# Attention weighting on four row groups of the array: latents without padding, one PSUM bank per batch, set between two halves of an output step

## The chip, the cores and the metric

The kernel runs on one core of a Trainium2 chip. The metric is the device time of one execution in microseconds (us). Three executions of the kernel before took 1252.66, 1255.67 and 1258.81 us; the median is 1255.67. Times inside the kernel come from one execution recorded by the hardware profiler, whose span from first to last instruction is 1253.6 us. Engines: TensorE (PE in the rows; PEld is its weight load), VectorE (DVE), ScalarE (ACT), GpSimd (POOL) and SyncE (SP), which here only issues DMAs.

## The reference

128 sequences of 32 tokens and 512 features go through a latent attention with 32 heads, and the result is added to the input; a feed-forward part with low-rank adapters and 4-bit weights follows. What matters here is the attention:

```python
scores = jnp.einsum('bhqd,bhkd->bhqk', query, key_s) * scaling
attn = jax.nn.softmax(scores, axis=-1)
out = jnp.einsum('bhqk,bhkd->bhqd', attn, v)
out = out.transpose(0, 2, 1, 3).reshape(b, s, NH * VD)
return out @ w_o
```

The keys and values are products of a latent of 64 numbers per token. The kernel has folded those weights into the query projection and the output projection in an earlier stage, so that the probabilities are multiplied with the latents themselves, and the 64 numbers per head that come out go through one folded output weight.

## The kernel before

The function `attend` works through 4096 tokens in 16 chunks of 256 tokens (CT), each chunk in two halves of 16 heads (hf 0 and 1). A chunk and a half make a unit u = 2c + hf; there are 32. 256 tokens are two tiles (tl) of 128, and a tile holds four batches (b) of 32 tokens. For a unit TensorE does four things:

- `queries` (Q): 16 outputs of 128x256, each the sum of five matmuls, into four PSUM banks (k modulo 4, so every bank is written twice). VectorE takes the even ones (`rope`, two multiplications into rot_a and rot_b), ScalarE the odd ones (`nope`, into heads). The fifth output (k = 4) goes into the bank of the first and waits for the rope of the first (`rope_scaled`). GpSimd adds rot_a and rot_b (`add`), and SyncE then sends rot into heads with eight DMAs (`place`).
- `scores` (S): 16 matmuls of 128 rows and 32 columns of the array; they wait for the eight DMAs of `place`.
- `weigh` (W): probabilities times latents. The 32 keys of a batch lie on 32 partitions; the stationary operand is kc_pad, in which the latents of one batch stand beside zeros in the other 96 rows, so each of 16 matmuls uses 128 rows and 64 columns. The result of all four bank stages overwrites the banks of the queries, in the order of tokens: two batches a bank.
- `output` (O): for each tile tl 24 matmuls of 512 columns (c_hi and c_lo times n_hi and n_lo).

Fp32 matmuls (S and W) appear in the records twice each, so 16 matmuls give 32 records.

Between S and W of a unit lies the softmax: VectorE's `shift` (transpose, maximum, subtraction), ScalarE's `exps`, VectorE's `normalise` (sum, reciprocal, product, transpose into probs). After W, `weighed_hi` on ScalarE copies a bank into c_hi rounded, and `weighed_lo` on VectorE writes the rest into c_lo; then O can start. `residual` adds x to the finished output of a chunk, and SyncE stores it.

The order on each engine is written out by hand. With v for a unit, TensorE's is Q(v+1), O(v-1, tile 1), W(v), S(v+1), O(v, tile 0). VectorE does rope(v+1), normalise(v), the residual once a chunk, weighed_lo(v), shift(v+1). The engines meet by semaphores alone. Each engine runs its queue in order, so VectorE starts an operation only after those written ahead of it.

Of the kernel before, what the change touches and what calls it, by code (L numbers as in the profile page):

```python
# [15 lines left out]
F32 = mybir.dt.float32  # L16
# [3 lines left out]
ALU = mybir.AluOpType  # L20
# [3 lines left out]
P = 128  # L24
# [539 lines left out]
def attend(nc, t, w, scratch, f):  # L564
# [4 lines left out]
    with ExitStack() as ctx:  # L569
# [6 lines left out]
        kc_pad = sb("kc_pad", [P, CTL, BT, KVR])  # L576
# [14 lines left out]
        banks = [ps(f"bank{i}", [P, 2, CT]) for i in range(4)]  # L591
        weighed = lambda k: banks[k][:, :, :].rearrange("p b (j s) -> p b j s", s=S)
# [5 lines left out]
        kc_zero = sem("kc_zero")  # L598
# [31 lines left out]
        def _(sp):  # L630
# [23 lines left out]
            def load_latents(c, first):  # L654
                cols = bass.ds(c * CT, CT)
                if first:
                    sp.wait_ge(kc_zero, 1)
                else:
                    sp.wait_ge(c_bank, 8 * c)
# [16 lines left out]
            def store(c):  # L676
                sp.wait_ge(x_added, c + 1)
                sp.dma_start(x_slice(scratch["x1"], c), x_out[:, :, :]).then_inc(x_stored, 16)
# [54 lines left out]
        def _(pe):  # L733
            def queries(c, hf, first):
# [5 lines left out]
                for k in range(8):  # L740
                    g = k // 2
                    if k < 4:
                        if not first:
                            pe.wait_ge(c_lo_done, 4 * (u - 2) + k + 1)
# [4 lines left out]
                    for m in range(2):  # L749
# [4 lines left out]
                        out = banks[k % 4][:, m, :]  # L754
# [25 lines left out]
            def weigh(c, hf, last_queries):  # L780
# [3 lines left out]
                if hf == 0:  # L784
                    pe.wait_ge(kc_loaded, 64 * (c + 1))
# [11 lines left out]
            def output(c, hf, tl, first):  # L797
                u = 2 * c + hf
                if hf == 0 and tl == 0 and not first:
                    pe.wait_ge(x_added, c)  # L800
                pe.wait_ge(c_hi_done, 4 * u + 2 * tl + 2)
                pe.wait_ge(c_lo_done, 4 * u + 2 * tl + 2)
                toks = slice(tl * P, (tl + 1) * P)
                for j in range(HH // 2):
# [4 lines left out]
                mm.then_inc(out_done, 1)  # L809
# [6 lines left out]
            output(0, 0, 0, True)  # L816
            with pe.Fori(1, NC) as c:
                queries(c, 0, False)
                output(c - 1, 0, 1, False)
                weigh(c - 1, 1, False)  # L820
                scores(c, 0, False)
                output(c - 1, 1, 0, False)
                queries(c, 1, False)
                output(c - 1, 1, 1, False)
                weigh(c, 0, False)
                scores(c, 1, False)
                output(c, 0, 0, False)
            output(NC - 1, 0, 1, False)
            weigh(NC - 1, 1, True)
            output(NC - 1, 1, 0, False)  # L830
            output(NC - 1, 1, 1, False)

        @block.scalar
        def _(act):
# [7 lines left out]
            def nope(c, hf, first):  # L842
# [3 lines left out]
                for g in range(4):  # L846
                    act.wait_ge(q_bank, 8 * u + 2 * g + 2)
                    bank = banks[(2 * g + 1) % 4]
                    nc.scalar.activation(heads[0:64, 4 * g:4 * g + 3:2, :], bank[0:64, :, :], ACT.Copy)  # L849
                    nc.scalar.activation(heads[64:128, 4 * g + 1:4 * g + 4:2, :], bank[64:128, :, :], ACT.Copy)\  # L850
# [640 lines left out]
```

## Time and profile before

| what | value |
|---|---|
| median of three executions | 1255.67 us |
| the profiled execution, span | 1253.6 us |
| TensorE busy | 1190.0 us, 95% |
| VectorE busy | 688.2 us, 55% |
| ScalarE busy | 444.6 us, 35% |
| GpSimd busy | 237.7 us, 19% |
| granted TensorE clock, mean | 0.971 |

For the profiled execution the page gives its span and no time beside it; the span lies 2.1 us under the median of the three executions and within their spread. The attention loop fills most of the span (some 180 to 1045 us). In the page's first part the share of an engine says how full it is over the whole program; what bounds a stage is read from the timeline of that stage.

### The profile page before, as it was taken

The page shows a single profiled execution, that of the slowest core. Times are in us where ns is not written, and L with a number is a line of the kernel's source. Part 1 is how long each engine was busy: PE and PEld are TensorE (multiplying, and loading weights), DVE is VectorE, ACT ScalarE, POOL GpSimd, SP SyncE. Part 2 cuts the span into 40 slices and gives each one's busy share as a digit, 9 for nine tenths or more (in the row PEclk, how much of TensorE's full clock was granted, in tenths as well). Part 3 has the DMA queues.
Part 4 walks back from the last instruction along what each step waited for, and adds up shares of the span by engine and source line. Part 5 has one row for each costly group of instructions (what it writes and reads, how often), then busy time and mean ns, then how long its engine had stood idle before and what let it go on. Part 6 is the DMA issues. An engine that isn't in the chain of part 4 may idle for free. (4 is left out here: it accounts for less than half of the span.)

```text
span 1253.6 us, 24809 instructions
## 1 busy us (share of the span) xinstructions
PE 1190.0 (95%) x8128; PEld 962.7 (77%) x8128; DVE 688.2 (55%) x1077; ACT 444.6 (35%) x930; POOL 237.7 (19%) x401
## 2 busy tenths in 40 slices
PE   6999965999999999999999999999999995799998
PEld 5888845778888788887888877888878873577776
DVE  2555524565666666566655656656666566423333
ACT  4778733332332323333233323333233222122221
POOL 2121102111221112221112211122111212022220
PEclk9999968999999999999999999999999997889999
DMA  7776522322213232132321232212232125135443
GB/s 202 226 206 208 175 59 52 86 49 82 75 44 100 53 86 75 44 89 64 86 75 44 78 74 82 79 44 75 67 87 74 46 78 153 37 101 146 145 128 116
DMA packets 102598, 118.80 MB, mean 95 GB/s; under 512 B 23323, under 2 KB 71970, under 8 KB 102438
## 3 DMA queue, kind: packets, MB, share of 16 engines
q1 hardware_dynamic: 93030, 101.78, 29.7%
q10 hardware_dynamic: 9536, 16.65, 4.6%
q8 instruction: 14, 0.23, 0.1%
q14 instruction: 18, 0.15, 0.0%
HBM read 60.71 MB, written 24.12 MB: 68 GB/s over the span
## 5 line engine op out<-in xcount | busy, mean ns | idle before, releaser
L897 POOL TENSOR_TENSOR rot<-rot_a,rot_b 128x512 f32<-128x512 f32 x128 | 165.8, 1296 | 668.3 <-DVE rot_b L925 668.3
L806 PE MATMUL o_ps<-n_hi,c_hi 128*128 128x512 f32 x512 | 205.4, 401 | 0.0
L808 PE MATMUL o_ps<-n_hi,c_lo 128*128 128x512 f32 x512 | 201.9, 394 | 0.0
L807 PE MATMUL o_ps<-n_lo,c_hi 128*128 128x512 f32 x512 | 201.9, 394 | 0.0
L925 DVE TENSOR_TENSOR rot_a<-bank,tab 128x512 f32<-128x512 f32 x128 | 88.5, 691 | 197.9 <-PE bank L760 197.9
L756 PE MATMUL bank<-q_split,w_hi 128*128 128x256 f32 x512 | 145.8, 285 | 9.3 <-DVE q_split L913 9.3
L849 ACT ACTIVATE heads<-bank 64x512 f32<-64x512 f32 x128 | 75.8, 592 | 209.1 <-PE bank L760 209.1
L859 ACT ACTIVATE c_hi<-bank 128x512 fp32r<-128x512 f32 x128 | 76.5, 597 | 200.7 <-PE bank L793 200.7
L757 PE MATMUL bank<-q_split,w_lo 128*128 128x256 f32 x512 | 145.4, 284 | 0.0
L758 PE MATMUL bank<-q_split,w_hi 128*128 128x256 f32 x512 | 145.3, 284 | 0.0
L759 PE MATMUL bank<-q_split,w 128*128 128x256 f32 x512 | 145.3, 284 | 0.0
L760 PE MATMUL bank<-q_split,w 128*128 128x256 f32 x512 | 145.3, 284 | 0.0
L962 DVE TENSOR_TENSOR c_lo<-bank,c_hi 128x512 fp32r<-128x512 f32 x128 | 88.5, 692 | 71.7 <-ACT c_hi L859 71.7
L793 PE MATMUL bank<-probs,kc_pad 128*64 128x256 f32 x1024 | 119.0, 386 | 4.2 <-DVE probs L954 4.2
L806 PEld LDWEIGHTS o_ps<-n_hi,c_hi 128*128 128x128 f32 x512 | 96.5, 188 | 32.9 <-issue 12.8
L808 PEld LDWEIGHTS o_ps<-n_hi,c_lo 128*128 128x128 f32 x512 | 96.4, 188 | 22.6
L807 PEld LDWEIGHTS o_ps<-n_lo,c_hi 128*128 128x128 f32 x512 | 96.5, 188 | 19.8
L793 PEld LDWEIGHTS bank<-probs,kc_pad 128*64 128x64 f32 x1024 | 71.3, 138 | 49.0 <-issue 12.7
L756 PEld LDWEIGHTS bank<-q_split,w_hi 128*128 128x128 f32 x512 | 98.8, 193 | 13.2 <-ACT q_split L840 11.0
L757 PEld LDWEIGHTS bank<-q_split,w_lo 128*128 128x128 f32 x512 | 98.8, 193 | 1.2
L759 PEld LDWEIGHTS bank<-q_split,w 128*128 128x128 f32 x512 | 98.7, 193 | 0.0
L758 PEld LDWEIGHTS bank<-q_split,w_hi 128*128 128x128 f32 x512 | 98.7, 193 | 0.0
(147 smaller groups left out, 1949.7 us busy)
## 6 DMA issues: line engine op xcount, KB each, us to landing
heads<-rot SPq DMA_DIRECT2D x256, 128.0 KB, 2.5
x_in<-in_x SPq DMA_DIRECT2D x16, 512.0 KB, 6.0
wo<-in_L_attn_w_o SPq DMA_DIRECT2D x8, 1024.0 KB, 5.6
x_res<-in_x SPq DMA_DIRECT2D x16, 512.0 KB, 4.3
s_x<-x_out SPq DMA_DIRECT2D x16, 512.0 KB, 3.2
out<-y ACTq DMA_DIRECT2D x32, 256.0 KB, 3.3
x<-s_x ACTq DMA_DIRECT2D x28, 256.0 KB, 3.1
b_rows<-s_lora_bf SPq DMA_DIRECT2D x100, 32.0 KB, 2.0
```

The costliest lines, as they stand in the source:

```text
L756: pe.matmul(out, w["w0_hi"][:, cols], q_split[:, 0, :], start=True, stop=False)
L757: pe.matmul(out, w["w0_lo"][:, cols], q_split[:, 0, :], start=False, stop=False)
L758: pe.matmul(out, w["w0_hi"][:, cols], q_split[:, 1, :], start=False, stop=False)
L759: pe.matmul(out, w["w1"][:, cols], q_split[:, 2, :], start=False, stop=False)
L760: mm = pe.matmul(out, w["w1"][:, cols], q_split[:, 3, :], start=False, stop=True)
L793: mm = pe.matmul(weighed(k)[64 * e:64 * e + 64, m, :, :], kc_pad[:, tl, b, :], probs[:, tl, e, :], start=True, stop=True)
L806: pe.matmul(o_ps[:, tl, :], c_hi[:, j, toks], w["n_hi"][:, n, :], start=(n == 0), stop=False)
L807: pe.matmul(o_ps[:, tl, :], c_hi[:, j, toks], w["n_lo"][:, n, :], start=False, stop=False)
L808: mm = pe.matmul(o_ps[:, tl, :], c_lo[:, j, toks], w["n_hi"][:, n, :], start=False, stop=(n == 15))
L897: nc.gpsimd.tensor_tensor(rot[:, :, g, :], rot_a[g % 2][:, :, :], rot_b[g % 2][:, :, :], ALU.add).then_inc(rope_added, 1)
L925: ins = nc.vector.tensor_tensor(dst[:, :, :], src, tab[:, m, :, :], ALU.mult)
L962: nc.vector.tensor_tensor(view(c_lo), weighed(k), view(c_hi).bitcast(F32), ALU.subtract).then_inc(c_lo_done, 1)
```

## The change

The latents lie unpadded: `latents` has a batch's 32 keys on that batch's 32 partitions, loaded by one DMA instead of four, and the memset of the padding goes. The 16 matmuls of `weigh` use 32 rows and 64 columns each, four row groups one after another, and batch b writes its own bank b. Since a tile now touches all four banks, ScalarE and VectorE take the result in two pieces of 128x1024 instead of four of 128x512, and the second piece of ScalarE waits for the first of VectorE and for the output step that still reads c_hi.

The order changes too. On TensorE the output step O(v-1, tile 1) is cut in two halves of 12 matmuls, W(v) stands between them, and S(v+1) follows the second half. On VectorE `normalise` stands right behind `shift`, ahead of the next `rope`; the residual is two additions of one tile each, the first between `normalise` and the `rope` of hf = 1, the second behind `weighed_lo`; the split of the next queries moves from inside `shift` to behind a rope.

```diff
-        kc_pad = sb("kc_pad", [P, CTL, BT, KVR])
+        latents = sb("latents", [P, CTL, KVR])
...
-        banks = [ps(f"bank{i}", [P, 2, CT]) for i in range(4)]
-        weighed = lambda k: banks[k][:, :, :].rearrange("p b (j s) -> p b j s", s=S)
+        bank = ps("bank", [P, 4, 2, CT])
+        weighed = bank[:, :, :, :].rearrange("p b t (j s) -> p b t j s", s=S)
...
-                for b in range(BT):
-                    src = scratch["kc"][cols, :].rearrange("(n p) r -> p n r", p=P)[b * S:(b + 1) * S, :, :]
-                    sp.dma_start(kc_pad[b * S:(b + 1) * S, :, b, :], src).then_inc(kc_loaded, 16)
+                sp.dma_start(latents[:, :, :], scratch["kc"][cols, :].rearrange("(n p) r -> p n r", p=P))\
+                    .then_inc(kc_loaded, 16)
...
-                for k in range(4):
-                    for m in range(2):
-                        tl, b = divmod(2 * k + m, BT)
+                for tl in range(CTL):
+                    for b in range(BT):
+                        rows = slice(b * S, (b + 1) * S)
                         for e in range(2):
-                            mm = pe.matmul(weighed(k)[64 * e:64 * e + 64, m, :, :], kc_pad[:, tl, b, :],
-                                           probs[:, tl, e, :], start=True, stop=True)
-                    mm.then_inc(c_bank, 1)
+                            mm = pe.matmul(weighed[64 * e:64 * e + 64, b, tl, :, :], latents[rows, tl, :],
+                                           probs[rows, tl, e, :], start=True, stop=True)
+                mm.then_inc(c_bank, 1)
...
-            def weighed_hi(c, hf):
+            def weighed_hi(c, hf, first=False):
 
                 u = 2 * c + hf
-                for k in range(4):
-                    act.wait_ge(c_bank, 4 * u + k + 1)
-                    dst = c_hi[:, :, 64 * k:64 * k + 64].rearrange("p j (b s) -> p b j s", b=2)
-                    nc.scalar.activation(dst, weighed(k), ACT.Copy).then_inc(c_hi_done, 1)
+                for tl in range(CTL):
+                    if tl == 0:
+                        act.wait_ge(c_bank, u + 1)
+                    else:
+                        if not first:
+                            act.wait_ge(out_done, 2 * u)
+                        act.wait_ge(c_lo_done, 2 * u + 1)
+                    dst = c_hi[:, :, tl * P:(tl + 1) * P].rearrange("p j (b s) -> p b j s", s=S)
+                    nc.scalar.activation(dst, weighed[:, :, tl, :, :], ACT.Copy).then_inc(c_hi_done, 1)
...
-            def chunk(c, first_residual, last=False):
+            def chunk(c, first, last=False):
+
+                normalise(c - 1, 1, False)
                 rope(c, 0, False)
-                normalise(c - 1, 1, False)
                 weighed_lo(c - 1, 1)
                 shift(c, 0)
+                normalise(c, 0, False)
+                residual(c - 1, 0, first)
                 rope(c, 1, False)
-                normalise(c, 0, False)
-                residual(c - 1, first_residual)
+                if not last:
+                    split_q(c + 1)
                 weighed_lo(c, 0)
-                shift(c, 1, not last)
+                residual(c - 1, 1, first)
+                shift(c, 1)
```

TensorE's order in `attend` before, from the end of an output step to the start of the next (L793 is W, L776 is S, L806 to L808 are O; REGISTER_ALU and ISA rows prepare waits):

```order
L806 MATMUL o_ps<-n_hi,c_hi 128x512
L807 MATMUL o_ps<-n_lo,c_hi 128x512
L808 MATMUL o_ps<-n_hi,c_lo 128x512
L783 REGISTER_ALU
L787 ISA
L793 MATMUL bank<-probs,kc_pad 64x256 x16
L767 ISA
L768 REGISTER_ALU
L769 ISA
L776 MATMUL s_ps<-heads,keys 32x256 x16
L801 ISA
L806 MATMUL o_ps<-n_hi,c_hi 128x512
```

And of the changed kernel at the same place (L789 is W, L772 is S, L804 to L806 are O):

```order
L804 MATMUL o_ps<-n_hi,c_hi 128x512
L805 MATMUL o_ps<-n_lo,c_hi 128x512
L806 MATMUL o_ps<-n_hi,c_lo 128x512
L789 MATMUL bank<-probs,latents 64x256 x16
L804 MATMUL o_ps<-n_hi,c_hi 128x512
L805 MATMUL o_ps<-n_lo,c_hi 128x512
L806 MATMUL o_ps<-n_hi,c_lo 128x512
...
L806 MATMUL o_ps<-n_hi,c_lo 128x512
L772 MATMUL s_ps<-heads,keys 32x256 x16
L804 MATMUL o_ps<-n_hi,c_hi 128x512
```

The last 12 matmuls of the output step have moved from ahead of W to between W and S; from the end of Q to S TensorE has the same matmuls as before.

VectorE's order before, from the last rope of a chunk's second half to the next shift (L925 is rope, L946 to L954 normalise, L970 the residual, L962 weighed_lo, L934 the first step of shift):

```order
L925 TENSOR_TENSOR rot_a<-bank,tab 128x512 [waits rope_added,q_bank]
L925 TENSOR_TENSOR rot_b<-bank,tab 128x512
L946 TENSOR_REDUCE den<-soft 128x32 [waits exped]
L948 RECIPROCAL rden<-den 128x32 [waits den_done]
L950 TENSOR_TENSOR soft<-soft,rden 128x1024 [waits rden_done]
L954 STREAM_TRANSPOSE probs<-soft 128x1024 [waits c_bank,normed]
L970 TENSOR_TENSOR x_out<-o_ps,x_res 128x1024 [waits x_loaded,out_done]
L962 TENSOR_TENSOR c_lo<-bank,c_hi 128x2x8x32 [waits c_hi_done] x4
L934 STREAM_TRANSPOSE soft<-s_ps 128x1024 [waits scored]
```

And of the changed kernel, from the shift of the first half (L946 to L951) to the first ropes of the second half (L956 to L964 are normalise, L981 the residual of tile 0, L937 rope):

```order
L946 STREAM_TRANSPOSE soft<-s_ps 128x1024 [waits scored]
L949 TENSOR_REDUCE mx<-soft 128x32 [waits scores_turned]
L951 TENSOR_TENSOR soft<-soft,mx 128x1024 [waits max_done]
L956 TENSOR_REDUCE den<-soft 128x32 [waits exped]
L958 RECIPROCAL rden<-den 128x32 [waits den_done]
L960 TENSOR_TENSOR soft<-soft,rden 128x1024 [waits rden_done]
L964 STREAM_TRANSPOSE probs<-soft 128x1024 [waits c_bank,normed]
L981 TENSOR_TENSOR x_out<-o_ps,x_res 128x512 [waits x_loaded,out_done]
L937 TENSOR_TENSOR rot_a<-bank,tab 128x512 [waits rope_added,q_bank]
L937 TENSOR_TENSOR rot_b<-bank,tab 128x512
```

Before, the rope rows stood ahead of normalise; now the first rope of a unit stands behind the whole softmax of the unit before it, and in every second unit behind a residual as well.

## Rows read from the trace of the kernel before

**Rows 1.** The page's first part, TensorE, VectorE and others over the span.

```profile
PE 1190.0 (95%) x8128; PEld 962.7 (77%) x8128; DVE 688.2 (55%) x1077; ACT 444.6 (35%) x930; POOL 237.7 (19%) x401
```

**Rows 2.** Timeline of TensorE over one unit: start, length, engine, line, names.

```profile
505.85 0.28 PE L760 MATMUL bank<-q_split,w 128*128 128x256 f32 x1
505.97 0.39 PE L806 MATMUL o_ps<-n_hi,c_hi 128*128 128x512 f32 x1
...
511.64 3.67 PE L793 MATMUL bank<-probs,kc_pad 128*64 128x256 f32 x32
515.24 1.93 PE L776 MATMUL s_ps<-heads,keys 128*32 128x256 f32 x32
517.11 0.50 PE L806 MATMUL o_ps<-n_hi,c_hi 128*128 128x512 f32 x1
...
522.78 0.28 PE L756 MATMUL bank<-q_split,w_hi 128*128 128x256 f32 x1
...
527.58 0.28 PE L756 MATMUL bank<-q_split,w_hi 128*128 128x256 f32 x1
...
549.19 0.28 PE L756 MATMUL bank<-q_split,w_hi 128*128 128x256 f32 x1
```

**Rows 3.** Timeline of VectorE, GpSimd and SyncE's queue there; last, landing times of L673.

```profile
505.06 0.69 DVE L925 TENSOR_TENSOR rot_a<-bank,tab 128x512 f32<-128x512 f32 x1 [1.11 <-PE bank L760]
505.67 0.68 DVE L925 TENSOR_TENSOR rot_b<-bank,tab 128x512 f32<-128x512 f32 x1
...
506.42 1.30 POOL L897 TENSOR_TENSOR rot<-rot_a,rot_b 128x512 f32<-128x512 f32 x1 [1.11 <-DVE rot_b L925]
...
507.75 5.25 SPq L673 DMA_DIRECT2D heads<-rot  x8
...
DMA to landing us min/median/max: 2.4/2.5/2.7
```

**Rows 4.** Timeline of TensorE in the first two units of the loop.

```profile
192.55 0.28 PE L760 MATMUL bank<-q_split,w 128*128 128x256 f32 x1
201.70 3.64 PE L776 MATMUL s_ps<-heads,keys 128*32 128x256 f32 x32 [8.87 <-DMA heads<-rot]
205.27 0.54 PE L756 MATMUL bank<-q_split,w_hi 128*128 128x256 f32 x1
...
210.41 0.38 PE L756 MATMUL bank<-q_split,w_hi 128*128 128x256 f32 x1
...
219.70 5.13 PE L793 MATMUL bank<-probs,kc_pad 128*64 128x256 f32 x32 [4.24 <-DVE probs L954]
224.76 1.93 PE L776 MATMUL s_ps<-heads,keys 128*32 128x256 f32 x32
```

**Rows 5.** Timeline of VectorE and ScalarE: the steps of the softmax.

```profile
506.26 1.21 DVE L946 TENSOR_REDUCE den<-soft 128x32 f32<-128x1024 f32 x1
509.25 1.25 DVE L954 STREAM_TRANSPOSE probs<-soft 128x1024 f32<-128x1024 f32 x1
...
517.24 1.25 DVE L934 STREAM_TRANSPOSE soft<-s_ps 128x1024 f32<-128x1024 f32 x1 [0.56 <-PE s_ps L776]
519.78 1.23 DVE L941 TENSOR_TENSOR soft<-soft,mx 128x1024 f32<-128x1024 f32 x1
521.04 1.06 ACT L863 ACTIVATE soft<-soft 128x1024 f32<-128x1024 f32 x1 [5.08 <-DVE soft L941]
```

**Rows 6.** The copies out of PSUM and the residual, groups and one row of the timeline.

```profile
L859 ACT ACTIVATE c_hi<-bank 128x512 fp32r<-128x512 f32 x128 | 76.5, 597 | 200.7 <-PE bank L793 200.7
L962 DVE TENSOR_TENSOR c_lo<-bank,c_hi 128x512 fp32r<-128x512 f32 x128 | 88.5, 692 | 71.7 <-ACT c_hi L859 71.7
538.33 1.22 DVE L970 TENSOR_TENSOR x_out<-o_ps,x_res 128x1024 f32<-128x1024 f32 x1 [1.53 <-PE o_ps L808]
```

**Rows 7.** Stretches: length, busy times by engine, granted clock (after POOL), DMA share, GB/s.

```profile
15.00:20.00 5.00, 2.65 (x19) 2.38 (x17) 2.20 (x9) 4.48 (x16) 1.83 (x8) 1.00 1.04 392
21.40:24.60 3.20, 3.19 (x16) 2.82 (x15) 2.19 (x6) 2.23 (x6) 0.60 (x4) 0.50 0.62 145
196.00:205.00 9.00, 3.30 (x32) 1.57 (x32) 0.00 (x0) 0.00 (x0) 0.00 (x0) 0.50 0.62 148
219.40:222.60 3.20, 2.90 (x14) 1.71 (x16) 0.50 (x2) 0.60 (x1) 0.00 (x0) 0.50 0.85 199
223.00:1048.00 825.00, 822.20 (x5938) 672.94 (x5934) 508.00 (x636) 260.09 (x428) 156.29 (x122) 1.00 0.26 69
```

**Rows 8.** Timeline of TensorE: its idle stretch ahead of a matmul early in the program.

```profile
20.31 0.91 PE L257 MATMUL turn_ps<-mix,x_in 128*128 128x128 f32 x6 [2.66 <-issue]
```

More of the change, by code:

```diff
@@ L655, in load_latents @@
                 cols = bass.ds(c * CT, CT)
[L656 to L659, printed above, removed]
-                for b in range(BT):
-                    src = scratch["kc"][cols, :].rearrange("(n p) r -> p n r", p=P)[b * S:(b + 1) * S, :, :]
-                    sp.dma_start(kc_pad[b * S:(b + 1) * S, :, b, :], src).then_inc(kc_loaded, 16)
+                if not first:
+                    sp.wait_ge(c_bank, 2 * c)
+                sp.dma_start(latents[:, :, :], scratch["kc"][cols, :].rearrange("(n p) r -> p n r", p=P))\
+                    .then_inc(kc_loaded, 16)
             def place(c, hf, first):
@@ L742, in queries @@
                     if k < 4:
-                        if not first:
-                            pe.wait_ge(c_lo_done, 4 * (u - 2) + k + 1)
+                        if k == 0 and not first:
+                            pe.wait_ge(c_lo_done, 2 * (u - 1))
                     elif k % 2 == 0:
@@ L808, in output @@
                     mm = pe.matmul(o_ps[:, tl, :], c_lo[:, j, toks], w["n_hi"][:, n, :], start=False, stop=(n == 15))
-                mm.then_inc(out_done, 1)
+                if pairs[-1] == HH // 2 - 1:
+                    mm.then_inc(out_done, 1)
+            every = range(HH // 2)
+            early, late = range(HH // 4), range(HH // 4, HH // 2)
             queries(0, 0, True)
@@ L815, in _, with chunk @@
             scores(0, 1, False)
-            output(0, 0, 0, True)
-            with pe.Fori(1, NC) as c:
+            output(0, 0, 0, every, True)
+            def chunk(c, first):
                 queries(c, 0, False)
-                output(c - 1, 0, 1, False)
+                output(c - 1, 0, 1, early, first)
                 weigh(c - 1, 1, False)
+                output(c - 1, 0, 1, late, first)
                 scores(c, 0, False)
-                output(c - 1, 1, 0, False)
+                output(c - 1, 1, 0, every, first)
                 queries(c, 1, False)
-                output(c - 1, 1, 1, False)
+                output(c - 1, 1, 1, early, first)
                 weigh(c, 0, False)
+                output(c - 1, 1, 1, late, first)
                 scores(c, 1, False)
-                output(c, 0, 0, False)
-            output(NC - 1, 0, 1, False)
+                output(c, 0, 0, every, False)
+            chunk(1, True)
+            with pe.Fori(2, NC) as c:
+                chunk(c, False)
+            output(NC - 1, 0, 1, early, False)
             weigh(NC - 1, 1, True)
-            output(NC - 1, 1, 0, False)
-            output(NC - 1, 1, 1, False)
+            output(NC - 1, 0, 1, late, False)
+            output(NC - 1, 1, 0, every, False)
+            output(NC - 1, 1, 1, every, False)
         @block.scalar
@@ L884, in _ @@
             chunk(NC - 1, True)
+            exps(NC - 1, 1)
             weighed_hi(NC - 1, 1)
@@ L888, in _ @@
         def _(pool):
-            nc.gpsimd.memset(kc_pad[:, :, :, :], 0.0).then_inc(kc_zero, 1)
             def add(c, hf, first):
@@ L928, in _, with shift @@
             sv = soft[:, :].rearrange("p (h k) -> p h k", k=S)
-            def shift(c, hf, split_next=False):
+            def shift(c, hf):
                 u = 2 * c + hf
@@ L958, in weighed_lo, with residual @@
                 u = 2 * c + hf
-                for k in range(4):
-                    dve.wait_ge(c_hi_done, 4 * u + k + 1)
-                    view = lambda a: a[:, :, 64 * k:64 * k + 64].rearrange("p j (b s) -> p b j s", b=2)
-                    nc.vector.tensor_tensor(view(c_lo), weighed(k), view(c_hi).bitcast(F32),
+                for tl in range(CTL):
+                    dve.wait_ge(c_hi_done, 2 * u + tl + 1)
+                    view = lambda a: a[:, :, tl * P:(tl + 1) * P].rearrange("p j (b s) -> p b j s", s=S)
+                    nc.vector.tensor_tensor(view(c_lo), weighed[:, :, tl, :, :], view(c_hi).bitcast(F32),
                                             ALU.subtract).then_inc(c_lo_done, 1)
-            def residual(c, first):
-                dve.wait_ge(out_done, 4 * c + 4)
+            def residual(c, tl, first):
+                dve.wait_ge(out_done, 4 * c + 3 + tl)
                 dve.wait_ge(x_loaded, 16 * (c + 1))
@@ L985, in _ @@
             shift(0, 0)
+            normalise(0, 0, True)
             rope(0, 1, False)
-            normalise(0, 0, True)
+            split_q(1)
             weighed_lo(0, 0)
-            shift(0, 1, True)
+            shift(0, 1)
             chunk(1, True)
@@ L995, in _ @@
             weighed_lo(NC - 1, 1)
-            residual(NC - 1, False)
+            residual(NC - 1, 0, False)
+            residual(NC - 1, 1, False)
 def ffn_weights(nc, t, f, scratch):
```

42 lines of the change are left out of this document (20 added, 22 removed).

## The prediction

> **What bounds the kernel now.** I read the page's shares first, then the stretches with their clock, then one unit of the attention loop in TensorE's timeline. TensorE is busy for 95% of the span [rows 1], and between 223 and 1048 us for 822.2 of 825.0 us at the full clock [rows 7]. One unit shows why: Q's last matmul starts at 505.85, O follows at 505.97, W at 511.64, S at 515.24, O at 517.11, the next Q at 522.78, and the Q after that at 549.19 [rows 2]. The reader is to see that no row there has an idle time. A unit takes 549.19 - 522.78 = 26.41 us, and it is the sum of TensorE's own work: W 3.60 (511.64 to 515.24), S 1.87, each O 5.67.
>
> A change that shortens TensorE's work therefore moves the end until something else is late. So I looked for what lies just under this chain. The closest is the way from Q to S. S needs the rope part of the queries in heads. VectorE's last rope step ends at 505.67 + 0.68 = 506.35, GpSimd adds from 506.42 to 507.72, SyncE issues eight DMAs from 507.75 to 513.00, about 0.65 us apart; the last one starts at about 513.00 - 0.61 = 512.39 and lands 2.5 us later, at 514.9 [rows 3]. S starts at 515.24. Measured from Q's last matmul (505.85), the data is there at 9.05 us and S starts at 9.39. The first unit shows the same way with no other work on TensorE: Q's last matmul at 192.55, S at 201.70 after 8.87 us of idle time that a landing ended [rows 4], so 9.15 us after Q. That is the earliest S in any unit, whatever W costs: before, TensorE has only 9.39 - 9.15 = 0.24 us to gain there.
>
> **The change part by part.**
>
> *W on row groups.* 16 matmuls in 3.60 us before. If the four row groups overlap as completely as one could wish, 3.60 / 4 = 0.90; if they overlap in pairs 1.80; if not at all 3.60. No row of before has a matmul on a lower row group, so these are the bounds. I take 0.9 to 1.2.
> The Trainium skill ("TensorE: Matmul & The Clock Gate", Part 3, measured speedup) gives 3.07 times for four row groups of 32; by that W would be an estimated 1.2 us. No run here shows it yet.
>
> *From Q to S.* TensorE now has O's first half 2.83 (5.67 / 2), W 0.9, O's second half 2.83, and one more change of shape. Q's last matmul to S would be 0.12 + 2.83 + 0.9 + 2.83 + 0.1 to 0.2 = 6.8 to 6.9 us. But S may not start before 9.15. The whole saving of 2.7 us a unit turns into a wait of some 2.2 us for the DMAs, and only 0.24 us is left. Any W up to about 3.1 us gives the same S. Gain: 30 units (2 to 31) x 0.24 = 7.2 us.
>
> *Normalise ahead of rope.* This adds a wait. Behind normalise on VectorE's queue stand the ropes, and Q's fifth output (k = 4) waits for the first rope. Counted from S's start (515.24): shift starts at 2.00 (517.24) and its subtraction ends at 519.78 + 1.23, 5.77; exp from 521.04 to 522.10, 6.86; normalise takes 4.24 (506.26 to 509.25 + 1.25) where a register step stands ahead of its transpose, as at the start of a chunk, and by the other durations about 0.1 less elsewhere [rows 5]. So probs is written at 11.1 (hf = 0 next) or 11.0. The rope pair takes 505.06 to 506.35 = 1.29, overlapping the row ahead by 0.08 [rows 3]. First rope ready: 11.14 - 0.08 + 1.29 = 12.35 for even units. For odd units the residual of tile 0 stands between; 128x512 from PSUM took VectorE 0.69 [rows 6], 0.61 net of the overlap: 11.03 - 0.08 + 0.61 + 1.29 = 12.85. TensorE would start k = 4 at 527.58 - 515.24 = 12.34 [rows 2]. A rope that came late is seen once before, in unit 1, where the first rope was ready at 210.35: k = 4 started at 210.41, 5.14 after its Q instead of 4.80, with a first matmul of 0.38 instead of 0.28 [rows 4]. So with 0.06 for the semaphore and 0.1 for the restart, odd units lose about 0.65 to 0.7 and even ones 0.1 to 0.2. 15 x 0.7 + 15 x 0.17 = 13 us. What if these stalls hide? They could not, since S is measured from Q's end; they cost nothing only if VectorE's steps were shorter than now.
>
> *Two pieces instead of four after W.* 128x1024 costs ScalarE about 1.0 to 1.1 (exp of that size 1.06, rows 5) and VectorE 1.22, as the residual of that size [rows 6]. First piece: c_hi 0.43 after W's last matmul, c_lo ready 0.43 + 1.06 + 0.03 + 1.22 = 2.7 later. O(v, tile 0) comes more than 5 us after W, so it is covered. Second piece starts when O's second half is done (about 7.0 after Q's last) and ends near 9.4, with the second residual 10.0; shift is due at 9.15 + 2.0 = 11.15. Covered by 1.1 us, and W may be 0.9 us longer before that is used up. Cost 0.
>
> *The loads.* Three DMAs fewer a chunk and no memset: they are off every chain here (they stand behind `place` of hf = 0). 0.
>
> *Start and end of the loop, once each.* In unit 1 nothing stands between S(0) and Q(1), so Q's k = 4 must wait for the whole softmax: shift at 205.39 was 3.69 after S; the rope follows 10.25 later (2.00 to 12.35, less 0.1), at about 215.7 instead of 210.35. That is 5.3 us later, and S(1) comes 9.15 after Q instead of 224.76 - 215.18 = 9.58: net +4.9. Idle times of over 5 us now stand ahead of k = 4 and of S(1). Idle stretches of that size lowered the clock: after 8.87 us idle S took 3.57 (201.70 to 205.27) instead of 1.87, after 4.24 us W took 5.06 (219.70 to 224.76) instead of 3.60 [rows 4], at a granted clock of 0.50 [rows 7]. One such loss more than before: +1.5. At the end W falls by 2.7 with nothing but the softmax to wait for (11.1 against 1.87 + 5.67 + 2.83 = 10.4 after S, so 0.7 lost), and the last residual is 0.5 shorter: -2.5. Sum +4.
>
> *Sum without the clock:* -7.2 + 13 + 4 = +10 us, span 1263.5.
>
> **The clock.** Each unit now has TensorE idle for about 2.2 us ahead of S (3.6 - 0.9 - 0.24 - the change of shape), where before there was none in 825 us [rows 7]. The shortest idle stretch that the rows show ahead of a fall is 2.66 us at 20.31 [rows 8]: the clock was 1.00 from 15 to 20 and 0.50 from 21.4 to 24.6. Which side 2.2 us falls on, the trace does not say; it is nearer to 2.66 than to none. Bounds: no fall, 0; a fall in every unit, 31 x 1.5 = 46 us (price 1.46 to 1.70, from the two matmul groups above). I take every second unit: 15 x 1.5 = 22, less 4 where the loss hides under the wait of k = 4 (about 0.6 in half of them) = 18. The idle stretches come at a period that TensorE's clock control need not share, so a part of the units is more likely than all or none.
> The Trainium skill ("TensorE: Matmul & The Clock Gate", the part on HAM oscillation) says that a kernel whose bursts of matmuls are separated by waits keeps falling to the low clock. By it the falls recur in the loop; this trace agrees for its long idle stretches only (0.50 after 8.87 and 4.24 us).
>
> **The rivals.**
> 1. *Forecast: S waits for place, k = 4 waits for rope, and the clock falls in part of the units.* 1253.6 + 10 + 18 = 1282; with the 2.1 us by which the median of the runs lies over the profiled span, 1284. Own range 1272 to 1302. Chance 0.48.
> 2. *Same, but 2.2 us idle is too short for the clock.* 1263.5 + 2.1 = 1265.5, own range 1258 to 1270. For it: the shortest idle stretch with a fall was longer, 2.66 us. Chance 0.30.
> 3. *The row groups do not overlap.* W 3.6: O, W, O end at 9.6, S 0.2 later than before; the second c_lo, 2.7 us later, delays shift by 0.4 (even) and 1.1 (odd unit ahead), and k = 4 with it, which gives 0.2 + 0.4 + 0.75 = about 1.4 us a unit, 1253.6 + 30 x 1.4 + 4 + 2 = 1302. Clock stays. Against it: S, on quarters of the columns, takes 1.87 us for as many records as W's 3.60 on halves, so parts of the array do work side by side [rows 2]. Chance 0.08.
> 4. *Not slower.* The exchange on VectorE costs nothing, because its steps run shorter once GpSimd and the ropes no longer share their stretch: then -7.2, +4 and no falls, 1252 with the offset. It decides at 0.6 us of VectorE time a unit. Against it: the steps had these durations in the first unit too [rows 4, 5]. Chance 0.11.
> 5. *The whole saving arrives,* 2.7 us x 31 = 84, 1172. It would need `place` to land 2.5 us earlier, and nothing in the change touches it. Chance 0.03.
>
> **How the numbers follow.** What can be told from no change is about 0.5%, 6.3 us: 1249.4 to 1261.9. Faster: case 5 and a little of case 4, 0.05. Same: the rest of case 4 and a quarter of case 2, 0.17. Slower: 0.78. Predicted is case 1, 1284. The range takes case 2 whole and case 3's middle: 1256 to 1303; outside are case 5, most of case 4 and the far end of case 3.
>
> **What would show it.** In the changed profile: W's records in about 0.9 to 1.2 us; S about 9.15 us after Q's last matmul in every unit, with an idle stretch near 2.2 us that a heads<-rot landing ended; an idle stretch of about 0.6 us in the middle of odd Qs ended by rot_b; the granted clock under 1.00 between 230 and 1040 us. S earlier than 9.1 us after Q would break the main step; a clock of 1.00 throughout gives case 2; W near 3.6 us case 3.

## The result, and the profile after

The changed kernel takes 1285.39 us (median of four executions, 1282.97 to 1291.32), the kernel before 1256.07 in the same comparison. The ratio is 1.0245, with a 95% interval of 1.0213 to 1.0278: 2.5% slower. Predicted were 1284 us, with a range of 1256 to 1303. The profiled execution is the slowest of the four, with a span of 1289.2 us against 1253.6, so the traces differ by 35.6 us where the medians differ by 29.3.

The page of the changed kernel: the shares of the engines, the granted clock of TensorE in 40 slices (tenths), and the group of W.

```profile
PE 1152.9 (89%) x8128; PEld 924.2 (72%) x8128; DVE 676.5 (52%) x1029; ACT 435.5 (34%) x866; POOL 235.2 (18%) x400
PEclk9999967898999999999999999989999998889999
L789 PE MATMUL bank<-probs,latents 32*64 32x256 f32 x1024 | 35.8, 387 | 1.9 <-ACT heads L859 1.4 <-DVE probs L964 0.6
```

TensorE is busy for 37 us less than in [rows 1], and its share has fallen from 95% to 89%. W's group was busy for 119.0 us before (the page before, line 793) and is now for 35.8. That is 83 us, of which not all shows in the total, because other groups are busy for longer at a lower clock (S's for 89.5 us instead of 63.6). The work of W went, and the time did not.

TensorE's timeline over the same part of a unit as [rows 2] (L756 ends Q, L804 to L806 are O, L789 is W, L772 is S; what ended an idle time stands in brackets):

```profile
502.23 0.28 PE L756 MATMUL bank<-q_split,w 128*128 128x256 f32 x1
502.35 0.39 PE L804 MATMUL o_ps<-n_hi,c_hi 128*128 128x512 f32 x1
...
504.89 0.39 PE L806 MATMUL o_ps<-n_hi,c_lo 128*128 128x512 f32 x1
505.21 1.12 PE L789 MATMUL bank<-probs,latents 32*64 32x256 f32 x32
506.26 0.50 PE L804 MATMUL o_ps<-n_hi,c_hi 128*128 128x512 f32 x1
...
508.93 0.40 PE L806 MATMUL o_ps<-n_hi,c_lo 128*128 128x512 f32 x1
511.27 1.93 PE L772 MATMUL s_ps<-heads,keys 128*32 128x256 f32 x32 [1.95 <-DMA heads<-rot]
```

W takes 1.05 us (505.21 to 506.26) instead of 3.60. But S starts at 511.27, 9.04 us after Q's last matmul, where it was 9.39. Ahead of it TensorE has been idle for 1.95 us, and the release is a landing of place. SyncE's queue in that unit, and the landing times of its line in all units:

```profile
504.12 5.25 SPq L669 DMA_DIRECT2D heads<-rot  x8
...
DMA to landing us min/median/max: 2.4/2.5/3.7
```

These are the figures of [rows 3]: 1.89 us after Q the eight DMAs begin, they take 5.25 us to issue, and the last lands some 2.5 us after its start. Nothing on this way has moved. One unit stands apart: in unit 4 SyncE took 1.8 us to issue one of the eight, and S came 10.35 us after Q. In the other units of the loop it came 8.95 to 9.29 us after Q, with 1.84 to 2.19 us of idle time ahead of it.

The granted clock is the second difference. Stretches as in [rows 7], for the loop and for one of the low stretches in it. Then S in that stretch with the first matmul of the next Q, and the first matmul of Q behind the S at 511.27, where the clock stayed at 1.00:

```profile
230.00:1047.00 817.00, 751.42 (x5702) 608.50 (x5703) 479.31 (x566) 242.52 (x354) 152.57 (x119) 0.96 0.26 67
538.20:541.20 3.00, 3.00 (x29) 1.36 (x22) 0.29 (x1) 0.00 (x0) 0.00 (x0) 0.50 0.16 44
```

```profile
537.59 3.27 PE L772 MATMUL s_ps<-heads,keys 128*32 128x256 f32 x32 [2.07 <-DMA heads<-rot]
...
546.76 0.28 PE L752 MATMUL bank<-q_split,w_hi 128*128 128x256 f32 x1
```

```profile
518.82 0.28 PE L752 MATMUL bank<-q_split,w_hi 128*128 128x256 f32 x1
```

Before, the loop ran at 1.00 throughout. Now the clock is 0.96 in the mean, because it goes to 0.50 in 17 of the 30 units of the loop, each time at the idle stretch ahead of S or within 0.8 us behind it. S then takes up to 3.6 us instead of 1.9, and where the fall comes later, part of the loss lies in the output step. From S to Q it is 546.76 - 537.59 = 9.17 us with a fall and 518.82 - 511.27 = 7.55 without: a fall costs 1.6 us there.

From S of unit 1 to S of unit 31 the loop took 792.2 us before and takes 824.4 now. Summed over its 30 units, the traces divide these 32.2 us so:

| part of the unit | before, us each | now, us each | sum over 30 units |
|---|---|---|---|
| Q's last matmul to S | 9.39 | 9.17 | -6.8 |
| Q itself (80 matmuls) | 9.47 | 9.72 | +7.4 |
| S to the first matmul of Q | 7.54 | 8.59 | +31.5 |

The first row is W and the wait for place, the second the wait of k = 4 (the fifth of the eight pairs of outputs in Q, so it starts halfway through Q), the third the clock, for no wait stands between S and Q. Of the 31.5 us, 28.8 are the 17 falls at 1.69 each; the other 2.7 lie right behind S of unit 1, where a low stretch that began in the idle time ahead of that S goes on. The remaining 3.4 us are +7.0 ahead of S(1) and -3.6 behind S(31).

### The profile page after: what moved, and what is told of

It reads as the page before. It is cut to its first block and busy times, and to the rows that moved or that the text cites. A ratio compares the mean times of both kernels' runs of the same rounds, so it can differ in the third digit from the quotient of the medians.

```text
span 1289.2 us, 24427 instructions
## 1 busy us (share of the span) xinstructions
PE 1152.9 (89%) x8128; PEld 924.2 (72%) x8128; DVE 676.5 (52%) x1029; ACT 435.5 (34%) x866; POOL 235.2 (18%) x400
## 5 line engine op out<-in xcount | busy, mean ns | idle before, releaser
L804 PE MATMUL o_ps<-n_hi,c_hi 128*128 128x512 f32 x512 | 211.9, 414 | 0.0
L806 PE MATMUL o_ps<-n_hi,c_lo 128*128 128x512 f32 x512 | 202.9, 396 | 0.0
L972 DVE TENSOR_TENSOR c_lo<-bank,c_hi 128x1024 fp32r<-128x1024 f32 x64 | 78.4, 1224 | 171.5 <-ACT c_hi L873 171.5
L752 PE MATMUL bank<-q_split,w_hi 128*128 128x256 f32 x512 | 148.5, 290 | 18.0 <-DVE q_split L925 9.4
L772 PE MATMUL s_ps<-heads,keys 128*32 128x256 f32 x1024 | 89.5, 509 | 76.9 <-DMA heads<-rot 68.9
L754 PE MATMUL bank<-q_split,w_hi 128*128 128x256 f32 x512 | 146.0, 285 | 0.0
L756 PE MATMUL bank<-q_split,w 128*128 128x256 f32 x512 | 145.8, 285 | 0.0
L804 PEld LDWEIGHTS o_ps<-n_hi,c_hi 128*128 128x128 f32 x512 | 98.6, 193 | 50.6 <-issue 31.7
L772 PEld LDWEIGHTS s_ps<-heads,keys 128*32 128x32 f32 x1024 | 39.2, 136 | 118.3 <-DMA heads<-rot 70.2
L877 ACT ACTIVATE soft<-soft 128x1024 f32<-128x1024 f32 x32 | 33.9, 1061 | 249.8 <-DVE soft L951 249.8
L937 DVE TENSOR_TENSOR rot_a<-bank,tab 128x512 f32<-128x512 f32 x128 | 87.1, 681 | 59.3 <-PE bank L756 57.9
L752 PEld LDWEIGHTS bank<-q_split,w_hi 128*128 128x128 f32 x512 | 99.3, 194 | 24.8 <-DVE rot_b L937 11.2
L806 PEld LDWEIGHTS o_ps<-n_hi,c_lo 128*128 128x128 f32 x512 | 97.2, 190 | 23.0
L873 ACT ACTIVATE c_hi<-bank 128x1024 fp32r<-128x1024 f32 x64 | 65.6, 1025 | 138.9 <-PE bank L789 76.4
L756 PEld LDWEIGHTS bank<-q_split,w 128*128 128x128 f32 x512 | 99.3, 194 | 0.0
```

Source lines behind the costliest of these rows:

```text
L752: pe.matmul(out, w["w0_hi"][:, cols], q_split[:, 0, :], start=True, stop=False)
L754: pe.matmul(out, w["w0_hi"][:, cols], q_split[:, 1, :], start=False, stop=False)
L756: mm = pe.matmul(out, w["w1"][:, cols], q_split[:, 3, :], start=False, stop=True)
L772: mm = pe.matmul(s_ps[b * S:(b + 1) * S, tl, e, :], keys[:, e, tok], heads[:, e:HH:2, tok], start=True, stop=True)
L804: pe.matmul(o_ps[:, tl, :], c_hi[:, j, toks], w["n_hi"][:, n, :], start=(n == 0), stop=False)
L806: mm = pe.matmul(o_ps[:, tl, :], c_lo[:, j, toks], w["n_hi"][:, n, :], start=False, stop=(n == 15))
```

## The experiments

All times are of kernels run beside the kernel before (1251 to 1256 us in each comparison). "S after Q" is the mean distance from Q's last matmul to S in the loop.

**The idle stretch filled.** Nine matmuls into the scores' PSUM ahead of the wait for place:

```diff
+                if not first:
+                    for i in range(9):
+                        pe.matmul(s_ps[:, 0, :, :], w["n_hi"][:, 0, 0:P], w["n_hi"][:, 0, :], start=True, stop=True)
                 pe.wait_ge(rope_placed, 128 * (u + 1))
```

> The changed kernel with nine matmuls of 512 columns more in each unit after the first, put between the second half of the output step and S; they write into the scores' PSUM and S overwrites them, so the result is the reference's. They fill about 9 x 0.22 = 1.9 us of the wait of 1.9 to 2.1 us for the DMAs of place. Theory (the wait for place is there whatever stands in it, and the idle stretch lowers the clock in 18 units at about 1.4 us each): S stays 9.0 to 9.3 us after Q's last matmul, the granted clock stays 1.00 from unit 2 on, the span falls from 1289.2 by some 25 to about 1264, although TensorE does more. Rival (the falls have another cause, or cost nothing): 1285 to 1290, as now, or above it, since work is added.

Measured: 1266.21 us, ratio 1.0093 (1.0065 to 1.0122), span 1267.9. One unit, where S now stands behind the fill without idle time of note, and the loop's clock:

```profile
528.95 2.24 PE L769 MATMUL s_ps<-n_hi 128*128 128x512 f32 x9
531.27 1.93 PE L775 MATMUL s_ps<-heads,keys 128*32 128x256 f32 x32
```

```profile
240.00:1000.00 760.00, 751.45 (x5728) 621.30 (x5728) 461.45 (x546) 234.53 (x344) 147.41 (x115) 1.00 0.27 70
```

The clock stays at 1.00, and with 279 needless matmuls the kernel is faster than the change by 21 us of span, or 19 by the medians. S comes 9.25 us after Q, where the changed kernel has 9.17, so the fill did not touch the wait. S to Q falls by 28.4 us over the loop. This shows the price of the clock and that the idle stretch is its cause. The k = 4 wait, no longer hidden behind slow outputs, is larger here: 10.6 us over the loop.

**VectorE's order put back,** rope ahead of normalise:

```diff
-                normalise(c - 1, 1, False)
                 rope(c, 0, False)
+                normalise(c - 1, 1, False)
...
-                normalise(c, 0, False)
-                residual(c - 1, 0, first)
                 rope(c, 1, False)
+                normalise(c, 0, False)
+                residual(c - 1, 0, first)
```

> The changed kernel with VectorE's order of before: rope ahead of normalise, everywhere. Theory (in odd units k = 4 of Q waits about 0.5 us for the first rope, and Q(1) waits 5 us): those waits go. W then waits for probs and starts about 4.8 us after Q's last matmul instead of 3.0, which costs nothing, since S waits for place until 9.05 anyway. Idle time moves from ahead of S to ahead of W, 1.8 us of it. Gain 15 x 0.5 + 5 + one or two clock falls: about 1273 if falls go on as now, down to 1250 if the shorter idle stretch no longer lowers the clock. Rival (VectorE's order is not what delays k = 4, or the later W delays S and the copies): 1285 or more.

Measured: 1253.09 us (ten executions), ratio 0.9987 (0.9970 to 1.0003), span 1247.4: just under the lower end of what was expected, and no difference from the kernel before. Most of the idle time now stands ahead of W instead of ahead of S:

```profile
538.50 1.12 PE L789 MATMUL bank<-probs,latents 32*64 32x256 f32 x32 [1.84 <-DVE probs L964]
...
542.68 1.93 PE L772 MATMUL s_ps<-heads,keys 128*32 128x256 f32 x32
```

The waits inside Q are gone (it takes 9.47 us again), S comes 9.25 after Q, and the clock falls in 2 units instead of 17. VectorE's order thus cost the change two things, the k = 4 waits and the falls of the clock. Whether the falls stay away because the idle stretch lies elsewhere or because it is a little shorter (some 1.84 us instead of 1.98) is not shown: both changed together.

**W on row groups alone,** with the orders of before on TensorE and VectorE (as above, and the output step uncut):

```diff
-                output(c - 1, 0, 1, early, first)
+                output(c - 1, 0, 1, every, first)
                 weigh(c - 1, 1, False)
-                output(c - 1, 0, 1, late, first)
```

> W on row groups alone: the orders of TensorE and VectorE as before the change (the output step uncut ahead of W, rope ahead of normalise), W 1.05 us instead of 3.6. Theory (place bounds S at 9.05 after Q's last matmul): the unit is 26.41 - 0.3 = 26.1 us plus clock falls, for S has 2 us of idle ahead of it as now: about 1253.6 - 9 - 3 = 1242 without falls, 1265 with 18 of them. Rival (the saving of W arrives once the order is let alone): 1253.6 - 2.6 x 31 = 1173.

Measured: 1287.49 us, ratio 1.0250 (1.0209 to 1.0291), span 1286.6. The saving of W did not arrive here either, so it is not the changed order that eats it. The 1265 were too low: the clock fell in 22 units, and S to Q grew by 39.6 us in all. S of one unit, slowed behind its wait, and W of the next, which takes no longer than in the changed kernel:

```profile
530.08 3.27 PE L772 MATMUL s_ps<-heads,keys 128*32 128x256 f32 x32 [2.36 <-DMA heads<-rot]
...
554.50 1.12 PE L789 MATMUL bank<-probs,latents 32*64 32x256 f32 x32
```

**W padded again in the changed order,** 128 rows, four DMAs and the memset:

```diff
-                            mm = pe.matmul(weighed[64 * e:64 * e + 64, b, tl, :, :], latents[rows, tl, :],
-                                           probs[rows, tl, e, :], start=True, stop=True)
+                            mm = pe.matmul(weighed[64 * e:64 * e + 64, b, tl, :, :], kc_pad[:, tl, b, :],
+                                           probs[:, tl, e, :], start=True, stop=True)
```

> The changed kernel with W on 128 rows again: the latents padded with zeros as before (four DMAs a chunk, the memset), the orders and the copies as changed. W takes 3.6 us instead of 1.05 in each of 32 units, 82 us of TensorE's work more. Theory (S waits for place until 9.1 us after Q, so W's length is worth next to nothing, and its idle time costs clock): S comes about 9.6 after Q with no idle ahead of it, the clock stays at 1.00 in the loop, the copies and shift come up to 1 us later and k = 4 with them: 1290 to 1302 span, within 1% of the changed kernel. Rival (W's saving did arrive and something else ate it): 1289 + 82 = 1371.

Measured: 1300.73 us, ratio 1.0368 (1.0352 to 1.0385), span 1298.4. TensorE does 82 us more in 32 units, and the kernel takes 15 us more by the medians (9 by the spans, as the changed kernel's profiled execution was its slowest). So the changed order by itself, with W as it was, costs 3.7% against the kernel before. S comes 9.59 after Q without idle time, the clock is 1.00, and Q waits 1.0 us a unit for the rope, as rival 3 of the prediction had it (1302):

```profile
530.26 3.67 PE L792 MATMUL bank<-probs,kc_pad 128*64 128x256 f32 x32
536.85 1.93 PE L776 MATMUL s_ps<-heads,keys 128*32 128x256 f32 x32
550.09 0.39 PE L756 MATMUL bank<-q_split,w_hi 128*128 128x256 f32 x1 [0.75 <-DVE rot_b L942]
```

**Place on two queues:** in the changed kernel, four of the eight DMAs on ScalarE's queue; SyncE keeps the other four.

```diff
+            def place_half(c, hf):
+                act.wait_ge(rope_added, 4 * (2 * c + hf) + 4)
+                for h in range(4):
+                    row = (64 if h % 2 == 0 else 0) + HR
+                    act.dma_start(heads[row:row + HR, h:HH:4, :], rot[HR * h:HR * h + HR, 1, :, :])\
+                        .then_inc(rope_placed, 16)
```

> The changed kernel with four of the eight DMAs of place issued on ScalarE's queue (behind nope) instead of SyncE's; everything is still computed. Theory (S waits because eight DMAs are issued one after another at 0.65 us on one queue): the last DMA starts 2.6 us earlier and lands 6.4 us after Q's last matmul; S follows its own work at 7.0 with no idle, the clock stays at 1.00, and the unit is 9.5 + 7.0 + 7.5 = 24.0 us plus 0.5 in odd units: span about 1205. Rival (the DMAs are bound by their transfers, not by the issue, or ScalarE's issuing delays its copies): S stays at 9.0, 1280 to 1290.

Measured: 1287.08 us, ratio 1.0279 (1.0239 to 1.0319), span 1285.7. My theory missed. The issues do end earlier, but a DMA now takes 4.3 us to land instead of 2.5 (timeline of ScalarE's queue, landing times by queue):

```profile
581.04 3.54 ACTq L867 DMA_DIRECT2D heads<-rot  x4
```

```profile
heads<-rot SPq DMA_DIRECT2D x128, 128.0 KB, 4.3
heads<-rot ACTq DMA_DIRECT2D x128, 128.0 KB, 4.3
```

The last of the eight now starts 4.6 us after Q instead of 6.5. But in that unit the eight landings come between 583.45 and 588.39, on average 0.71 us apart (0.3 to 1.1), where on one queue they are 0.67 apart on average, and S is released no earlier. So something behind the issue limits them too, at some 128 KB in 0.7 us. The 0.65 us that the next two expectations give for it is a little low.

**Place in two steps** on one queue, groups 0 and 1 in the middle of Q:

```diff
-                sp.wait_ge(rope_added, 4 * u + 4)
+                for part in range(2):
+                    sp.wait_ge(rope_added, 4 * u + 2 + 2 * part)
...
+                            sp.dma_start(heads[row:row + HR, 8 * part + h:8 * part + 8:4, :],
+                                         rot[HR * h:HR * h + HR, x, 2 * part:2 * part + 2, :])\
```

> The changed kernel with place in two steps: the rope parts of groups 0 and 1 leave after their addition, in the middle of Q, with eight DMAs of 64 KB; those of groups 2 and 3 after Q with eight more. All on SyncE's queue, everything is computed. With two queues the landings kept 0.65 us apart, so the transfers bound place. Theory (half of the bytes are left after Q): the last landing comes at 1.9 + 8 x 0.45 + 1.9 = 7.4 us after Q's last matmul instead of 9.05, the idle stretch ahead of S shrinks to about 0.4 us and the clock stays: 1289 - 30 x 1.6 - 25 = about 1216 span. Rival (the number of DMAs counts, not their bytes, 0.65 us each): S stays at 9.0 to 9.2 and the span at 1285 to 1290.

Measured: 1293.35 us, ratio 1.0300 (1.0279 to 1.0321), span 1292.3. A second miss. A DMA of 64 KB takes as long to issue as one of 128 KB:

```profile
577.76 10.37 SPq L670 DMA_DIRECT2D heads<-rot  x16
```

16 DMAs in 10.37 us are 0.65 us each. S comes 9.73 us after Q, later than with eight, since the second eight queue behind the first.

**Both limits eased:** two steps, the second issued half by SyncE and half by ScalarE.

> The changed kernel with place in two steps, and the second step (groups 2 and 3) issued half by SyncE and half by ScalarE. With two queues alone the landings stayed 0.65 us apart at twice the issue rate; with two steps on one queue the issues stayed 0.64 us apart at half the bytes. Theory (one queue issues a DMA of this kind every 0.64 us, and 128 KB take 0.65 us to move, so either limit alone keeps place where it is): with both taken away the last landing comes at 1.9 + 2.6 + 1.8 = 6.3 us after Q's last matmul, S follows TensorE's own work at 7.0 with no idle, the clock stays at 1.00, the unit is 24.0 us plus 0.5 in odd ones: span about 1289 - 30 x 2.1 - 24 = 1202. Rival (a third limit, such as a fixed rate of these DMAs over all queues): S at 9 to 10, 1285 to 1295.

Measured: 1228.08 us, ratio 0.9819 (0.9795 to 0.9844), span 1224.0. S comes 7.28 us after Q instead of 9.17, and the clock stays at 1.00 in the loop. This is the changed kernel with nothing but place altered, and it is 1.8% (1.6 to 2.1) faster than the kernel before instead of 2.5% slower: with the wait shortened, a part of the saving arrives. The landings also tell the two limits apart. Where both queues issue, they come 0.3 to 0.36 us apart, half of what 128 KB took, so the time behind the issue goes with the size (bytes and elements of 1 KB alike, which these runs do not tell apart), and the issue time of one queue does not. They also land 2.1 to 2.2 us after their start, not 4.3:

```profile
heads<-rot SPq DMA_DIRECT2D x384, 64.0 KB, 2.1
heads<-rot ACTq DMA_DIRECT2D x128, 64.0 KB, 2.2
```

The span is 22 us above what I expected. SyncE's twelve DMAs still take 7.8 us, so the last landing is at 7.2, not 6.3. And Q waits 34 us for the rope over the loop, instead of 7. ScalarE starts its copy of W later, behind its DMAs and the split of the queries, so that the second c_lo and the residual end later and the shift starts at 536.40, 3.6 us after its S (532.83) instead of 2.0. Q's wait, then what led to it:

```profile
546.74 0.39 PE L754 MATMUL bank<-q_split,w_hi 128*128 128x256 f32 x1 [1.41 <-DVE rot_b L950]
```

```profile
527.50 2.84 ACTq L868 DMA_DIRECT2D heads<-rot  x4
530.54 0.72 ACT L851 ACTIVATE q_split<-q_in 128x256 fp32r<-128x256 f32 x2 [3.42 <-issue]
531.28 1.03 ACT L882 ACTIVATE c_hi<-bank 128x1024 fp32r<-128x1024 f32 x1
...
535.80 0.68 DVE L994 TENSOR_TENSOR x_out<-o_ps,x_res 128x512 f32<-128x512 f32 x1
536.40 1.24 DVE L959 STREAM_TRANSPOSE soft<-s_ps 128x1024 f32<-128x1024 f32 x1
```

**The wait filled with the kernel's own work.** Rope ahead of normalise as above, and the output steps cut anew (the same for hf = 1):

```diff
+            head, rest = range(5), range(5, HH // 2)
...
                 queries(c, 0, False)
+                output(c - 1, 0, 0, rest, first)
                 output(c - 1, 0, 1, early, first)
                 weigh(c - 1, 1, False)
                 output(c - 1, 0, 1, late, first)
                 scores(c, 0, False)
-                output(c - 1, 1, 0, every, first)
+                output(c - 1, 1, 0, head, first)
```

> A version meant to be faster: rope ahead of normalise, and the output steps cut so that TensorE's work fills the stretch from Q to S. O(v-1, tile 0) keeps 15 matmuls ahead of Q and puts 9 behind it, then 12 of tile 1, W, 12 of tile 1, S: 0.1 + 2.1 + 2.8 + 1.05 + 2.9 = 9.0 us from Q's last matmul to S, where place lands at 9.05 to 9.25. Behind S stand 15 matmuls, 3.6 us. Theory (the saving is real once the wait is filled): the unit is 9.5 + 9.2 + 1.9 + 3.7 = 24.2 us instead of 26.4, clock 1.00, no k = 4 wait; span 1253.6 - 2.2 x 30 = about 1187. Rival (the shorter way from S to the next Q makes the softmax or the copies late, which waits again): 1230 or more.

Measured: 1184.17 us, ratio 0.9448 (0.9432 to 0.9463), span 1181.2: 5.5% faster than the kernel before and 7.9% faster than the change. One unit of it, and the loop's stretch:

```profile
535.39 1.12 PE L789 MATMUL bank<-probs,latents 32*64 32x256 f32 x32
...
539.47 1.93 PE L772 MATMUL s_ps<-heads,keys 128*32 128x256 f32 x32
541.33 0.51 PE L804 MATMUL o_ps<-n_hi,c_hi 128*128 128x512 f32 x1
```

```profile
240.00:940.00 700.00, 698.62 (x5572) 580.38 (x5571) 465.38 (x550) 237.59 (x347) 150.17 (x116) 1.00 0.30 76
```

TensorE is busy for 698.6 of 700 us. S comes 9.20 us after Q, where place lands, and 21 output matmuls, W and 12 more fill the way. A unit takes 24.2 us.

**The same with place in two steps.**

> The cut order of the output steps together with place in two steps. Theory: TensorE's own work sets the unit (24.0 us) and S never waits, so this is the faster of the two by 30 x 0.1 to 0.2 = 3 to 6 us: about 1183. Rival (place was covered already, or the sixteen DMAs disturb the loads of the queries): the same as the cut order alone, or slower.

Measured: 1186.19 us, ratio 0.9449 (0.9432 to 0.9465), span 1181.5. No difference from the run before it: place is covered already.

**The cut order with W padded,** the edit of the padded run above on the fastest version.

> The cut order of the output steps, which ran at a span of 1181.2, with W on 128 rows and padded latents. The same edit cost 9 us of span in the changed kernel, where S waits for place. Theory (in the cut order TensorE never waits, so W's length counts in full): 2.55 us x 31 more, about 1260. Rival (the row groups are worth little and the cut order alone made the gain): below 1200.

Measured: 1260.98 us, ratio 1.0078 (1.0054 to 1.0102), span 1258.6. In this order the row groups are worth 77 us, in the changed kernel 15 (medians; 77 and 9 by the spans). It is one edit, and the order around it decides what it brings.

## Why the prediction was right

The time, the direction and the likeliest case came as forecast, and the main mechanism is the one that it named. Not every term had its size. By its steps, in spans:

- **S waits for place.** Forecast 9.15 us after Q's last matmul and 7.2 us gained over the loop; measured 9.17 and 6.8. The data lands a little earlier than the 9.15 that was read from the first unit, and S came before 9.1 in 16 of the 30 units; a landing of place ended the wait all the same, so this does not break the step. The filled kernel (S at 9.25 with no idle time), the padded one (82 us of work for 9 us of span) and the relieved place (S at 7.28) show that it is this wait and nothing about W.
- **W** was taken at 0.9 to 1.2 us; it is 1.05. The estimate from the Trainium skill ("TensorE: Matmul & The Clock Gate", Part 3, measured speedup), 1.2, was a little high: four row groups gave 3.60 / 1.05 = 3.4.
- **k = 4 waits for the rope.** The mechanism was right and the size a little large: 13 us forecast, less 4 that hide behind falls of the clock, so 9; measured 10.6 with the clock undisturbed (the filled kernel), and 7.4 in the changed kernel. In odd units with no fall ahead, k = 4 starts 5.30 to 5.33 us after Q's start instead of 4.80, and Q is 0.6 us longer, against 0.65 to 0.7 forecast; even units lose 0.1. Behind a fall that slows the output step alone nothing is left of it; behind one that slows S as well, which delays the softmax too, up to 0.6 us is, in odd units. That makes 3.2 us hidden, against 4. The rows below are of such a unit (11), where k = 4 comes 5.15 after Q's start.

VectorE's steps ahead of it, then TensorE, to be held against [rows 5] and the first of [rows 4]:

```profile
494.38 1.25 DVE L964 STREAM_TRANSPOSE probs<-soft 128x1024 f32<-128x1024 f32 x1
495.55 0.65 DVE L981 TENSOR_TENSOR x_out<-o_ps,x_res 128x512 f32<-128x512 f32 x1
496.12 0.67 DVE L937 TENSOR_TENSOR rot_a<-bank,tab 128x512 f32<-128x512 f32 x1
496.72 0.67 DVE L937 TENSOR_TENSOR rot_b<-bank,tab 128x512 f32<-128x512 f32 x1
```

```profile
497.45 0.39 PE L752 MATMUL bank<-q_split,w_hi 128*128 128x256 f32 x1 [0.20 <-DVE rot_b L937]
```

The residual took 0.65 us and its step in the chain 0.57, not 0.69 and 0.61.

- **The clock** was the term sized too small: 22 us forecast for the loop (15 falls at 1.5, before the 4 taken off above), 28.8 measured (17 falls at 1.69, 1.6 in most of them and 2.6 in unit 4, behind its idle stretch of 3.25 us). The price lies within the 1.46 to 1.70 that the rows gave, of which the lower end was taken. The number of falls was near by luck: "every second unit" was a choice between none and all that no row gave. Whether the clock would fall at all was a judgement too (0.48 against 0.30 for the case without), and the one row that bore on it, 2.66 us, spoke for the other case: here it fell behind 1.91 us. The run with the fill shows that it falls for this reason. The rule of the Trainium skill ("TensorE: Matmul & The Clock Gate", HAM oscillation) that bursts separated by waits keep falling to the low clock, which it tells of a kernel with longer waits, held for the changed kernel in 17 of 30 units. It did not for the kernel with rope first, whose idle stretches of 1.84 us left the clock at 1.00 but for two falls.
- **Start and end.** Forecast +6.4 and -2.5; measured +7.0, another 2.7 behind S(1) for the low clock there, and -3.6. The start shows the two waits that were named, k = 4 for the softmax and S for place (for the second the row says "issue", but the last landing of place came 0.09 us before S):

```profile
216.11 0.58 PE L752 MATMUL bank<-q_split,w_hi 128*128 128x256 f32 x1 [4.82 <-DVE rot_b L937]
...
231.79 3.64 PE L772 MATMUL s_ps<-heads,keys 128*32 128x256 f32 x32 [6.16 <-issue]
```

Summed, the forecast was +28 us of span, 1282; the profiled execution shows +35.6, 1289.2. The clock (7 too little) and the start (3 too little) account for that, with k = 4 and the end 1 to 2 us each the other way. That the median came within 2 us of the 1284 is partly luck. The profiled execution was the slowest of the four, at a mean clock of 0.944; the other three had 0.949 to 0.956 and spans of 1280.8 to 1285.4, which means less time at the low clock; their falls were not counted.

What I had wrong after the result is the nature of place. I took its bound for the issue rate of one queue, and two queues changed nothing. It has two limits of nearly the same size, the issue on a queue and what lies behind it, and only the run that eases both moved it.

## What to carry to other kernels

Before making TensorE's work shorter in a kernel that it fills, look for the next thing that lands just under it, and measure its distance from a fixed point (here 9.05 us against 9.39): that distance is all a shorter step can give, until the order puts other work there or the thing that lands is made earlier. The same edit was worth 15 us in one order and 77 in another. An idle stretch is not merely a saving that failed to come: two microseconds of it in each unit (62 us over the loop) cost nearly half as much again through the clock (28.8), and filling it with useless matmuls already paid.

## What the runs showed of the hardware

- An idle stretch of about 2 us in each unit of 27 us took the granted clock to 0.50 in 17 of 30 units (changed kernel, 1.84 to 2.19 us idle, once 3.25), and in 22 with 2.0 to 2.5 us, once 3.5 (row groups alone). With 2.0 to 2.3 us, once 2.7 (place on two queues), it fell in only 11, and with mostly 2.6 to 2.7 us (place in two steps) in 9, some of these behind 2.0 and 2.2 us or behind 3.5. Its length alone does not say how often the clock falls; where it lies in the unit, what stands beside it and how long the unit is may matter, and these runs do not tell them apart. That W stood ahead of it in all of these, and behind it in the kernel with two falls, is an observation and was not tested by itself.
- DMAs of 32 rows with elements of 1 KB took 0.65 us to issue on SyncE's queue with 128 KB and with 64 KB alike. Issued on two queues at once, they landed 0.7 us apart on average at 128 KB and 0.3 to 0.36 us at 64 KB.
- Matmuls of 32 rows and 64 columns on four row groups and two column halves ran 3.4 times as fast as padded ones on the two halves, with each batch in a bank of its own.
